# The second layer's cross attention computed in strips of 32 rows, with scores produced directly in the transposed layout

## The chip, the cores and the metric

The kernel runs on the 8 cores of one Trainium2 chip. Each core computes a part of the same network without talking to the others. The metric is the time of the slowest core in microseconds of the device; a median is taken over runs. Each core has a matrix engine (TensorE, in the profile PE and, for its weight loads, PEld), a vector engine (VectorE, DVE), an activation engine (ScalarE, ACT), a general one (POOL) and a queue that starts transfers (SP).

## The reference, cut to what matters

The network is a decoder of two layers: self attention, cross attention, experts; differential attention, cross attention, experts; a normalisation behind each. The change touches the second cross attention alone (x1 in the kernel): 16 heads of 8 columns, 128 queries to a core, and 320 keys, of which 64 are context and 256 the tokens of the sequence. Key 0 does not go through the softmax.

```python
q = x @ Wq.T
k = jnp.concatenate([x_text @ Wk.T, x @ Wk.T], axis=1)
v = jnp.concatenate([x_text @ Wv.T, x @ Wv.T], axis=1)
...
scores = jnp.einsum('bhnd,bhkd->bhnk', q, k) / jnp.sqrt(jnp.float32(d))
first = jnp.tanh(gate) * jnp.ones_like(scores[..., :1])
rest = jax.nn.softmax(scores[..., 1:], axis=-1)
attn = jnp.concatenate([first, rest], axis=-1)
out = jnp.einsum('bhnk,bhkd->bhnd', attn, v)
```

## The kernel before, in words

All data are float32; a float32 product appears in the trace as two matmul pieces, each with its weight load, a transposition as one piece. `ORDER` is one list of steps, and each engine runs through it and does its own part of every step, in that order. Steps wait for each other with semaphores. `Banks` hands out the eight PSUM banks of 512 columns: a step takes the next bank of its own pool (`SCORES`, `TURNS`, `REST`, `YS`, ...), and TensorE waits until the bank's last user has been read (`free`); readers wait for `full`. Since an engine works in order, such a wait holds all that is behind it.

In the stage that is changed the normalised tokens X are transposed into XC (`x1_turn`), together with the context: 319 columns. `x1_query` and `x1_keys` project all 16 heads at once, in one product each. A head is then picked out of the 128 rows by a mask: `mask_` multiplies the negated query with a column that is 1 in the head's 8 rows and 0 elsewhere, into QB. For each head s:

- `scores`: TensorE multiplies the masked query with the keys, 128 queries x 319 keys.
- `exps`: VectorE takes the row minimum of the negated scores (L1166); ScalarE does the exponential with that minimum as bias into PR (L894).
- `turn`: TensorE turns the probabilities in three transposes (L566), and VectorE (even heads, L1187) or ScalarE (odd heads, L868) copies them to PT.
- `values`, once for four heads: 12 products whose outputs go to four strips of 32 rows of one bank. The values' layout has 8 columns of values and 24 of ones for each head, so the same product gives the sum of the exponentials.

`attention` lays these out in rounds, with scores one head ahead and turns two heads behind. Then `x1_back` transposes heads 0 to 11 and, later, 12 to 15; `x1_heads` divides by the sums and adds the first key's part; the normalisation, the output product and the experts follow.

The first layer's self attention (a0) uses the same functions `scores`, `exps`, `turn`, `values`. The differential attention (d1) works otherwise: its heads lie in strips of 32 rows, `d1_up` makes scores only for their maxima (reduced by VectorE, L1195), `d1_top_turn` and `d1_top_add` put minus the maximum into an additional row of the query, and `d1_down` makes the scores again, turned, so that ScalarE's exponential (L947) writes the layout that the values need. `stay_busy` and `d1_fill` are products without use.

Of the kernel before, what the change touches and what calls it, by code (L numbers as in the profile page):

```python
# [31 lines left out]
P = 128  # L32
# [85 lines left out]
def d1_rounds():  # L118
# [6 lines left out]
    between[-3] += [("d1_fill", 3)]  # L125
    between[-2] += [("d1_fill", 3)]
    between[-1] += [("d1_top_turn", 0), ("d1_fill", 2)]
# [11 lines left out]
    return steps  # L139

# [41 lines left out]
def order():  # L182
# [18 lines left out]
    yield ("x1_keys",)  # L201
    yield ("x1_values",)
    yield from first_masks("x1")
    rounds = attention("x1", H, FIRST_MASKS)
    rounds[2].insert(0, ("x1_valued",))
    for r in rounds:
        yield from r[:-1] if r[-1] == ("values", "x1", G4 - 1) else r
    yield ("x1_back", 0)
    yield ("values", "x1", G4 - 1)
# [82 lines left out]
X1_VALUES = (5, 6, 7)  # L292
# [13 lines left out]
def decoder(nc, I, out):  # L306
    with ExitStack() as ctx:
# [88 lines left out]
        x1_keys = sb("x1_keys", [P, X1K])  # L396
# [17 lines left out]
        x1_spare = sb("x1_spare", [P, 2, X1K], BF16)  # L414
# [9 lines left out]
        padded = sem("padded")  # L424
# [50 lines left out]
        def probs(kind, s, qt):  # L475

            return PR[:, s % RING, qt * T:(qt + 1) * T]

# [27 lines left out]
        def _(pe):  # L506
# [35 lines left out]
            def scores(kind, s):  # L542
                if s == 0:
                    banks.await_read(pe, {"a0": "a0_k", "x1": "x1_k"}[kind])
# [5 lines left out]
                if kind == "a0":  # L550
                    for tt in range(QT):
                        last = mm(PS[:, i, tt * T:(tt + 1) * T], QB[:, s, tt * P:(tt + 1) * P], k_all[:, 0, :])
                else:
                    last = mm(PS[:, i, 0:X1K], QB[:, s, 0:P], x1_keys[:, :])
                last.then_inc(banks.full[i], 1)

            def turn(kind, s):
                if kind == "a0":
                    pe.wait_ge(arrived["second"], N_IN)
                    pe.wait_ge(probs_new, s + 1)  # L560
                else:
                    banks.await_read(pe, ("a", kind, s))
                i = banks.take(pe, ("t", kind, s), TURNS)
                if kind == "x1":
                    for kb in range(X1B):
                        last = pe.transpose(PS[:, i, kb * P:(kb + 1) * P], PR[:, s % RING, kb * P:(kb + 1) * P], ident)  # L566
                else:
                    for kt in range(QT):
                        for qt in range(QT):
                            last = pe.transpose(PS[:, i, kt * T + qt * P:kt * T + (qt + 1) * P],  # L570
                                                probs(kind, s, qt)[:, kt * P:(kt + 1) * P], ident)
                last.then_inc(banks.full[i], 1)

            def values(kind, g):
                for j in range(G4):
                    banks.await_read(pe, ("t", kind, G4 * g + j))
# [150 lines left out]
            def d1_fill(n):  # L727
# [69 lines left out]
            def x1_keys_():  # L797
                banks.await_read(pe, ("x1_x", 1))
                i = banks.take(pe, "x1_k", TURNS)
                mm(PS[:, i, 0:X1K], V["x1_wk"], XC[:, 0:X1K]).then_inc(banks.full[i], 1)  # L800
# [43 lines left out]
            def f1_down(e):  # L844
                banks.await_read(pe, ("f1_h", e))
                i = banks.take(pe, ("f1_y", e), YS)
                for t in range(HH):
# [7 lines left out]
                    "d1_project": d1_project, "d1_out": d1_out, "d1_up": d1_up, "d1_down": d1_down, "d1_fill": d1_fill, "d1_top_turn": d1_top_turn,  # L855
                    "d1_values": d1_values, "d1_back": d1_back, "d1_on_turn": d1_on_turn, "x1_context": x1_context, "x1_turn": x1_turn,
                    "x1_query": x1_query, "x1_keys": x1_keys_, "x1_values": x1_values, "x1_weights": x1_weights, "x1_back": x1_back,
# [7 lines left out]
        def _(act):  # L865
# [13 lines left out]
            def exps(kind, s):  # L879
                if kind == "a0":  # L880

                    banks.await_read(act, ("a", kind, s))
                    for qt in range(QT):
                        last = act.activation(probs(kind, s, qt), probs(kind, s, qt), ACT.Exp, scale=-1.0,  # L884
                                              bias=least[:, s, qt, 0:1], accum_out=sums[:, s, qt, 0:1])
                    last.then_inc(exp_new, 1)
                else:
                    if s == 0:
                        act.wait_ge(padded, 1)
                    if s >= RING:  # L890
                        banks.await_full(act, ("t", kind, s - RING))
                    i = banks.await_full(act, ("a", kind, s))
                    act.wait_ge(least_new, s + 1)
                    act.activation(PR[:, s % RING, 0:X1K], PS[:, i, 0:X1K], ACT.Exp, scale=-1.0,  # L894
# [667 lines left out]
```

## Time and profile before

| | us |
|---|---|
| median of 3 runs | 202.19 (201.73 to 202.27) |
| the profiled execution, its own time | 202.18 |
| its span on the slowest core (core 6) | 200.4 |
| spans of the other cores | 196.1 to 199.8 |
| TensorE busy with products | 173.4 (87%) |
| TensorE busy with weight loads | 129.5 (65%) |
| VectorE busy | 119.4 (60%) |
| ScalarE busy | 84.8 (42%) |
| POOL busy | 45.1 (22%) |

The span runs from the first to the last instruction of the core; the time of an execution includes what lies around it. Products are pipelined, so a product's record is longer than its place in the stream, and a busy TensorE is not one at its peak. The profile also lists the clock that was granted to TensorE, as a share of 2.4 GHz: 1.00 or, at 1.2 GHz, 0.50.

### The profile page before, as it was taken

To read this page: it belongs to the slowest core of one execution; us is meant where nothing else is said; L and a number is where in the kernel's file an instruction comes from. 1 tells how busy PE (TensorE), PEld (TensorE's weight loads), DVE (VectorE), ACT (ScalarE), POOL (GpSimd) and SP (SyncE) were. 2 spreads that over 40 slices of the span, in tenths; PEclk is the share of its full clock that TensorE was granted. 3 is DMA by queue.
4 is the path that set the end of the run, shared out by engine and by line. 5 is a ranking of instruction groups with operands and counts; after the bars stand their busy time and mean duration, and the time that the engine had idled before them with its cause. 6 is when DMAs were issued, how large, how long until landed. Compare 5 with 4: busy or idle time off the path is not lost.

```text
span 200.4 us, 4314 instructions; the slowest of 8 cores (196.1 to 200.4 us)
## 1 busy us (share of the span) xinstructions
PE 173.4 (87%) x1578; PEld 129.5 (65%) x1578; DVE 119.4 (60%) x408; ACT 84.8 (42%) x207; POOL 45.1 (22%) x67
## 2 busy tenths in 40 slices
PE   7859989969799898998999999948799988689991
PEld 7648767746589896987555343312696666468891
DVE  0487998844783676553886686402256966443743
ACT  2165888680438522404006546580102555515230
POOL 8185591101101012694900000000022000011001
PEclk9999999999999999999988999995579999999998
DMA  6704641059400000000000000000000000000000
GB/s 193 201 0 141 284 160 61 3 177 395 151 0 5 0 0 3 0 3 2 3 0 0 5 0 0 0 5 0 0 0 0 0 3 0 5 0 0 0 3 13
DMA packets 1284, 9.11 MB, mean 45 GB/s; under 512 B 240, under 2 KB 496, under 8 KB 752
## 3 DMA queue, kind: packets, MB, share of 16 engines
q1 hardware_dynamic: 1264, 8.84, 13.2%
q8 instruction: 13, 0.21, 0.5%
q14 instruction: 7, 0.06, 0.1%
HBM read 8.77 MB, written 0.07 MB: 44 GB/s over the span
## 4 chain that ended last, share of the span: by engine, by line
PE 52%; issue 14%; DVE 13%; ACT 7%; POOL 6%; DMA 4%; SPq 0%; POOLq 0%; DVEq 0%; ACTq 0%
PE PS L508 43%; DMA of_third<-in_third 4%; PE PS L570 3%; POOL QB L1044 2%; PE PS L566 2%; ACT PR L884 2%; PE PS L763 2%; POOL QB L1049 2%; DVE PR L1158 1%; DVE QB L1297 1%; ACT PT L868 1%; DVE acc L1348 1%; PE PS L741 1%; DVE x_mx L1300 1%; PE PS L521 1%
## 5 line engine op out<-in xcount | busy, mean ns | idle before, releaser
L508 PE MATMUL PS<-of_second 128*128 128x128 f32 x184 | 26.5, 294 | 2.2 <-DVEq L1216 1.1
L508 PEld LDWEIGHTS PS<-of_second 128*128 128x128 f32 x184 | 24.1, 207 | 5.3 <-DVEq L1299 2.1
L1195 DVE TENSOR_REDUCE d_top<-PS 128x2 f32<-128x512 f32 x32 | 20.4, 687 | 6.6 <-PE PS L508 6.2
L1055 POOL TENSOR_TENSOR rstd<-ve,neghalf 128x1 f32<-128x1 f32 x9 | 5.0, 557 | 82.6 <-DVE ve L1239 82.6
L508 PE MATMUL PS<-QB,d_k 32*128 32x512 f32 x64 | 20.5, 685 | 0.3 <-DVE d_top L1195 0.3
L508 PE MATMUL PS<-QB,d_qs 32*128 32x512 f32 x64 | 20.6, 673 | 0.0
L884 ACT ACTIVATE PR<-PR,least 128x256 f32<-128x256 f32 x32 | 16.0, 501 | 9.2 <-DVE least L1158 9.1
L508 PE MATMUL PS<-k_all,QB 128*128 128x256 f32 x64 | 16.4, 387 | 3.0 <-POOL QB L1035 2.1
L947 ACT ACTIVATE PR<-PS 128x512 f32<-128x512 f32 x16 | 9.0, 597 | 16.2 <-PE PS L508 16.0
L508 PEld LDWEIGHTS PS<-k_all,QB 128*128 128x128 f32 x64 | 11.1, 190 | 5.1 <-POOL QB L1035 2.5
L868 ACT COPY PT<-PS 128x512 f32<-128x512 f32 (+1 forms) x24 | 13.0, 540 | 2.6 <-PE PS L566 1.5
L1176 DVE TENSOR_SCALAR PR<-PR,recip 128x256 f32<-128x256 f32 x32 | 13.3, 456 | 0.6
L1059 POOL TENSOR_TENSOR rstd<-ve,neghalf 128x2 f32<-128x2 f32 x2 | 1.4, 712 | 48.7 <-DVE ve L1255 48.7
L1035 POOL TENSOR_SCALAR QB<-q_neg,of_first 128x256 f32<-128x256 f32 x13 | 12.0, 942 | 0.0
L1158 DVE CUSTOM_DVE_ANT_0 PR<-PS,bias_neg 128x256 f32<-128x256 f32 x32 | 12.0, 419 | 0.1
L570 PE MATMUL PS<-of_second,PR 128*128 128x128 f32 x64 | 9.8, 276 | 2.2 <-issue 1.2
L508 PE MATMUL PS<-x_keys,QB 128*128 128x319 f32 x32 | 11.4, 449 | 0.3 <-DVE QB L1149 0.2
L508 PEld LDWEIGHTS PS<-QB,d_qs 32*128 32x128 f32 x64 | 7.3, 196 | 5.9 <-issue 5.1
L894 ACT ACTIVATE PR<-PS,least 128x319 f32<-128x319 f32 x16 | 8.5, 532 | 6.0 <-DVE least L1166 5.9
L947 ACT ACTIVATE PT<-PS 128x512 f32<-128x512 f32 x16 | 8.6, 599 | 5.1 <-PE PS L508 5.1
L570 PEld LDWEIGHTS PS<-of_second,PR 128*128 128x128 f32 x64 | 7.4, 140 | 4.7 <-issue 3.8
L508 PEld LDWEIGHTS PS<-QB,d_k 32*128 32x128 f32 x64 | 7.3, 197 | 4.1 <-DVE QB L1202 2.3
(209 smaller groups left out, 332.9 us busy)
## 6 DMA issues: line engine op xcount, KB each, us to landing
of_sixth<-in_sixth SPq DMA_DIRECT2D x1, 3456.0 KB, 12.5
of_fourth<-in_fourth SPq DMA_DIRECT2D x1, 2056.0 KB, 8.3
of_fifth<-in_fifth SPq DMA_DIRECT2D x1, 1057.0 KB, 4.8
of_third<-in_third SPq DMA_DIRECT2D x1, 1025.0 KB, 9.0
of_first<-in_first SPq DMA_DIRECT2D x1, 586.0 KB, 4.3
of_second<-in_second SPq DMA_DIRECT2D x1, 320.0 KB, 4.8
d_w<-in_fifth SPq DMA_DIRECT2D x16, 4.0 KB
out<-X SPq DMA_DIRECT2D x1, 64.0 KB, 1.6
```

Of the source, the lines that this page charges most:

```text
L508: return pe.matmul(o, l, r, start=start, stop=stop, skip_group_check=True)
L566: last = pe.transpose(PS[:, i, kb * P:(kb + 1) * P], PR[:, s % RING, kb * P:(kb + 1) * P], ident)
L570: last = pe.transpose(PS[:, i, kt * T + qt * P:kt * T + (qt + 1) * P], probs(kind, s, qt)[:, kt * P:(kt + 1) * P], ident)
L868: act.copy(dst, src(i)).then_inc(banks.free[i], 1)
L884: last = act.activation(probs(kind, s, qt), probs(kind, s, qt), ACT.Exp, scale=-1.0, bias=least[:, s, qt, 0:1], accum_out=sums[:, s, qt, 0:1])
L894: act.activation(PR[:, s % RING, 0:X1K], PS[:, i, 0:X1K], ACT.Exp, scale=-1.0, bias=least[:, s, 0, 0:1]).then_inc(banks.free[i], 1)
L947: act.activation(d1_probs(g, kt, i), PS[:, k, :], ACT.Exp).then_inc(banks.free[k], 1)
L1035: pool.tensor_scalar(QB[:, s, :], q_neg[:, 0, :], mask[:, m:m + 1], None, ALU.mult).then_inc(masked_p, 1)
L1055: pool.tensor_tensor(rstd[:, q:q + 1], ve[:, q:q + 1], neghalf[:, :], ALU.pow).then_inc(rstd_new, 1)
L1158: last = dve.tensor_tensor_reduce(out=probs(kind, s, qt), in0=PS[:, i, qt * T:(qt + 1) * T], in1=bias_neg[:, qt, :], scale=1.0, scalar=HIG ...
L1176: last = dve.tensor_scalar(probs(kind, s, qt), probs(kind, s, qt), recip[:, s, qt, 0:1], None, ALU.mult)
L1195: dve.tensor_reduce(d1_top[:, g % 2, qt, :, at:at + 1].rearrange("p j w -> p (j w)"), PS[:, k, :].rearrange("p (j t) -> p j t", j=2), AX.X ...
```

## The change

The second cross attention takes the form of the differential attention.

- `x1_query` and `x1_keys` project each head into its own strip of 32 rows: 16 products with 8 columns of weights for the query, 16 for the keys in four banks. VectorE scales the query; ScalarE (`x1_keys`) multiplies the keys by `x1_rows[:, 0:1]` (1 in the 8 rows of a head) and adds `x1_rows[:, 1:2]` (-1 in the row behind them).
- `x1_up(n)`: scores of head n from 32 rows, 319 columns; VectorE takes the maximum into x1_top.
- `x1_top_turn(g)`, `x1_top_add(g)`: once for four heads the maxima are transposed and added to the query, as a ninth row.
- `x1_down(n)`: three products of 128 columns make the turned scores less the maximum; ScalarE's exponential writes them for `values` (into PR for heads 0 to 7, PT for 8 to 15).
- Masks, transposes of probabilities and their copies are gone. `values` uses 63 rows in the last of its three blocks. The copies of the value projection go from VectorE to ScalarE.
- The steps' order is written out by `x1_rounds`. POOL clears x1_top and the padding of the keys after the differential projections; the clearing of PR's padding goes. Three small operations are added on VectorE at the masks.

```diff
+def x1_rounds():
+    up, down = [("x1_up", n) for n in range(H)], [("x1_down", n) for n in range(H)]
+    steps = [("x1_keys", 0), ("x1_keys", 1)] + up[0:4] + [("x1_keys", 2), ("x1_keys", 3), ("fill", 2)] + up[4:8]
+    steps += [("x1_top_turn", 0), ("x1_top_add", 0), ("x1_values",), ("x1_valued",)]
+    for q in range(4):
+        steps += [up[8 + 2 * q], down[2 * q], up[9 + 2 * q], down[2 * q + 1]]
+        steps += {0: [("x1_top_turn", 1), ("x1_top_add", 1)], 1: [("fill", 1)],
+                  2: [("values", "x1", 0), ("x1_top_turn", 2), ("x1_top_add", 2)], 3: []}[q]
+    steps += down[8:12] + [("x1_top_turn", 3), ("x1_top_add", 3), ("values", "x1", 1)] + down[12:16]
+    return steps + [("values", "x1", 2), ("x1_back", 0), ("values", "x1", 3)]
...
-X1_VALUES = (5, 6, 7)
+X1_VALUES, X1_KEYS, X1_TURN = (5, 6, 7), (3, 4, 5, 7), (6,)
+X1_UP = ((0, 1, 2, 3, 4, 7), (0, 1, 2))
+X1_DOWN = ((3, 4, 7), (0, 1, 2, 3, 4, 7))
...
+        def x1_probs(h):
+            return (PR, PT)[h // RING][:, h % RING, 0:X1B * P]
...
@@ TensorE
                     for kb in range(X1B):
+                        n = min(P, X1K - kb * P)
                         for j in range(G4):
                             s = G4 * g + j
-                            last = mm(PS[STRIP * j:STRIP * (j + 1), i, 0:P], x1_vals[:, kb, s, :],
-                                      PT[:, s % RING, kb * P:(kb + 1) * P], kb == 0, kb == X1B - 1)
+                            last = mm(PS[STRIP * j:STRIP * (j + 1), i, 0:P], x1_vals[0:n, kb, s, :],
+                                      x1_probs(s)[0:n, kb * P:(kb + 1) * P], kb == 0, kb == X1B - 1)
...
             def x1_query():
                 banks.await_read(pe, ("x1_x", 0))
-                i = banks.take(pe, "x1_q", REST)
-                mm(PS[:, i, 0:P], V["x1_wq"], XC[:, TC - 1:TC - 1 + P]).then_inc(banks.full[i], 1)
+                k = banks.take(pe, "x1_q", X1_TURN)
+                for g in range(G4):
+                    for i in range(G4):
+                        h = G4 * g + i
+                        last = mm(PS[STRIP * i:STRIP * i + HD, k, g * P:(g + 1) * P], V["x1_wq"][:, HD * h:HD * (h + 1)],
+                                  XC[:, TC - 1:TC - 1 + P])
+                last.then_inc(banks.full[k], 1)
...
+            def x1_keys(g):
                 banks.await_read(pe, ("x1_x", 1))
+                k = banks.take(pe, ("x1_k", g), X1_KEYS)
+                for i in range(G4):
+                    h = G4 * g + i
+                    last = mm(PS[STRIP * i:STRIP * i + HD, k, 0:X1K], V["x1_wk"][:, HD * h:HD * (h + 1)], XC[:, 0:X1K])
+                last.then_inc(banks.full[k], 1)
+
+            def x1_up(n):
+                g, i = divmod(n, G4)
+                if n == 0:
+                    pe.wait_ge(x1_ready, 1)
+                if i == 0:
+                    banks.await_read(pe, ("x1_k", g))
+                k = banks.take(pe, ("u1", n), X1_UP[n >= 2 * G4])
+                rows = slice(STRIP * i, STRIP * (i + 1))
+                mm(PS[:, k, 0:X1K], x1_q[rows, g, :], x1_k[rows, g, 0:X1K]).then_inc(banks.full[k], 1)
+
+            def x1_top_turn(g):
+                for n in range(G4 * g, G4 * (g + 1)):
+                    banks.await_read(pe, ("u1", n))
+                i = banks.take(pe, ("m1", g), X1_TURN)
+                pe.transpose(PS[:, i, 0:P], x1_top[:, g, :], ident).then_inc(banks.full[i], 1)
+
+            def x1_down(n):
+                g, i = n // G4, (n + 2) % G4
+                banks.await_read(pe, ("m1", g))
+                k = banks.take(pe, ("l1", "x1", G4 * g + i), X1_DOWN[n >= 2 * G4])
+                rows = slice(STRIP * i, STRIP * (i + 1))
+                for kb in range(X1B):
+                    last = mm(PS[:, k, kb * P:(kb + 1) * P], x1_k[rows, g, kb * P:(kb + 1) * P], x1_qm[rows, g, :])
+                last.then_inc(banks.full[k], 1)
...
@@ ScalarE
+            def x1_down(n):
+                h = G4 * (n // G4) + (n + 2) % G4
+                i = banks.await_full(act, ("l1", "x1", h))
+                act.activation(x1_probs(h), PS[:, i, 0:X1B * P], ACT.Exp).then_inc(banks.free[i], 1)
...
@@ POOL, in d1_projected
+                if q == 1:
+                    banks.await_full(pool, ("x0_o", 1))
+                    pool.memset(x1_k[:, :, X1K:X1B * P], 0.0)
+                    pool.memset(x1_top[:, :, :], 0.0).then_inc(x1_cleared, 1)
...
@@ VectorE, in d1_masks_
+                dve.tensor_copy(x1_rows[:, 0:1], d1_only[:, 0:1])
+                dve.tensor_scalar(x1_rows[:, 1:2], d1_only[:, 1:2], -1.0, None, ALU.mult)
+                link(dve.tensor_scalar(x1_rows[:, 2:3], d1_only[:, 0:1], SCALE, None, ALU.mult))
...
+            def x1_up(n):
+                g, i = divmod(n, G4)
+                if n == 0:
+                    dve.wait_ge(x1_cleared, 1)
+                k = banks.await_full(dve, ("u1", n))
+                at = STRIP * i + HD
+                dve.tensor_reduce(x1_top[:, g, at:at + 1], PS[:, k, 0:X1K], AX.X, ALU.max).then_inc(banks.free[k], 1)
+
+            def x1_top_add(g):
+                i = banks.await_full(dve, ("m1", g))
+                dve.tensor_tensor(x1_qm[:, g, :], PS[:, i, 0:P], x1_q[:, g, :], ALU.add).then_inc(banks.free[i], 1)
```

## Rows read from the trace of the kernel before

**Rows 1.** The cores: span and mean granted clock.

```profile
core 0: 196.1 us, clock 0.991
...
core 6: 200.4 us, clock 0.955
```

**Rows 2.** Windows, core 6: busy time by engine, granted clock, DMA share, GB/s.

```profile
105.00:108.00 3.00, 3.00 (x18) 2.18 (x14) 1.88 (x4) 2.14 (x4) 0.00 (x0) 0.64 0.00 0
135.00:138.00 3.00, 2.95 (x16) 1.31 (x20) 1.00 (x4) 0.00 (x0) 0.00 (x0) 0.50 0.00 0
144.00:147.00 3.00, 3.00 (x16) 3.00 (x15) 0.77 (x5) 0.48 (x2) 0.00 (x0) 0.50 0.00 0
150.00:153.00 3.00, 2.80 (x21) 2.33 (x21) 1.22 (x5) 0.82 (x3) 1.31 (x3) 1.00 0.00 0
```

**Rows 3.** The chain of waits in the stage: start, duration, what.

```profile
157.59 0.54 PE PS L508 x2
...
171.59 0.90 PE PS L508 x24
```

**Rows 4.** Groups of the stage, 150.5 to 178.5: busy, mean ns, idle before.

```profile
L508 PE MATMUL PS<-x_keys,QB 128*128 128x319 f32 x32 | 11.4, 449 | 0.3 <-DVE QB L1149 0.2
L894 ACT ACTIVATE PR<-PS,least 128x319 f32<-128x319 f32 x16 | 8.5, 532 | 6.0 <-DVE least L1166 5.9
L566 PE MATMUL PS<-of_second,PR 128*128 128x128 f32 x48 | 7.8, 274 | 0.5 <-ACT PT L868 0.5
L1166 DVE CUSTOM_DVE_ANT_0 x_spare<-PS,shift 128x319 bf16<-128x319 f32 x16 | 7.7, 486 | 2.4 <-PE PS L508 2.4
...
L1187 DVE COPY PT<-PS 128x384 f32<-128x384 f32 x8 | 4.5, 558 | 3.8 <-PE PS L566 3.5
```

**Rows 5.** The timeline of the stage: start, duration, instructions, idle before.

```profile
151.66 1.00 PE L508 MATMUL PS<-XC,of_fifth 128*128 128x128 f32 x4 [0.20 <-ACT XC L868]
...
153.19 1.87 PE L508 MATMUL PS<-x_keys,QB 128*128 128x319 f32 x6
154.02 0.49 DVE L1166 CUSTOM_DVE_ANT_0 x_spare<-PS,shift 128x319 bf16<-128x319 f32 x1 [0.47 <-PE PS L508]
...
176.09 0.27 ACT L868 COPY x_or<-PS 128x128 f32<-128x128 f32 x1 [1.28 <-PE PS L508]
```

**Rows 6.** The timeline of the differential attention, core 6.

```profile
91.30 1.94 PE L508 MATMUL PS<-d_xT,of_fifth 128*16 128x128 f32 x64 [0.40 <-issue]
92.53 0.81 DVE L1370 TENSOR_SCALAR d_k<-PS,d_rows 128x512 f32<-128x512 f32 x1 [2.01 <-PE PS L508]
94.70 1.14 PE L508 MATMUL PS<-QB,d_qs 32*128 32x512 f32 x8
95.86 5.47 DVE L1195 TENSOR_REDUCE d_top<-PS 128x2 f32<-128x512 f32 x9 [1.58 <-PE PS L508]
...
110.45 0.18 PEld L508 LDWEIGHTS PS<-QB,d_qs 32*128 32x128 f32 x1
110.54 0.18 PEld L508 LDWEIGHTS PS<-QB,d_qs 32*128 32x128 f32 x1
...
113.58 1.07 PE L508 MATMUL PS<-PR,d_vals 128*32 128x512 f32 x8
```

**Rows 7.** The same third product of that batch on core 0.

```profile
108.83 0.18 PEld L508 LDWEIGHTS PS<-QB,d_qs 32*128 32x128 f32 x1
```

**Rows 8.** Two forms by line: min/median/max ns, first and last start.

```profile
L947 ACT ACTIVATE PR<-PS x16: 591/597/603, 105.2 to 128.2; 128x512 f32<-128x512 f32 x16
...
L1202 DVE TENSOR_TENSOR QB<-PS,QB x4: 691/692/692, 101.7 to 128.1; 128x512 f32<-128x512 f32 x4
```

**Rows 9.** The timeline around the masks.

```profile
66.96 0.16 DVE L1334 TENSOR_TENSOR gt<-top 128x1 f32<-128x1 f32 x1
...
67.70 0.23 ACT L928 ACTIVATE gt<-gt 128x1 f32<-128x1 f32 x1
...
68.06 0.29 DVE L1384 TENSOR_TENSOR x_v<-PS,x_rs 128x128 f32<-128x128 f32 x1 [0.95 <-ACT x_rs L963]
```

More of the change, by code:

```diff
@@ L200, in order @@
     yield ("x1_query",)
[L201 to L209, printed above, removed]
+    yield from x1_rounds()
     yield ("x1_heads", 0)
@@ L549, in scores @@
                 i = banks.take(pe, ("a", kind, s), SCORES)
[L550 to L554, printed above, removed]
+                for tt in range(QT):
+                    last = mm(PS[:, i, tt * T:(tt + 1) * T], QB[:, s, tt * P:(tt + 1) * P], k_all[:, 0, :])
                 last.then_inc(banks.full[i], 1)
             def turn(kind, s):
[L558 to L562, printed above, removed]
-                i = banks.take(pe, ("t", kind, s), TURNS)
[L564 to L571, printed above, removed]
+                pe.wait_ge(arrived["second"], N_IN)
+                pe.wait_ge(probs_new, s + 1)
+                i = banks.take(pe, ("t", kind, s), TURNS)
+                for kt in range(QT):
+                    for qt in range(QT):
+                        last = pe.transpose(PS[:, i, kt * T + qt * P:kt * T + (qt + 1) * P],
+                                            probs(kind, s, qt)[:, kt * P:(kt + 1) * P], ident)
                 last.then_inc(banks.full[i], 1)
@@ L879, in exps @@
             def exps(kind, s):
[L880 to L894, printed above, removed]
-                                   bias=least[:, s, 0, 0:1]).then_inc(banks.free[i], 1)
+                banks.await_read(act, ("a", kind, s))
@@ L897, in turn @@
+                for qt in range(QT):
+                    last = act.activation(probs(kind, s, qt), probs(kind, s, qt), ACT.Exp, scale=-1.0,
+                                          bias=least[:, s, qt, 0:1], accum_out=sums[:, s, qt, 0:1])
+                last.then_inc(exp_new, 1)
             def turn(kind, s):
-                if turned_by_vector(kind, s):
-                    return
                 if s >= RING:
                     banks.await_full(act, ("o", kind, (s - RING) // G4))
-                w = turned_columns(kind)
@@ L905, in values, with x1_valued @@
+            def x1_valued():
+                for kb in range(X1B):
+                    copy_out(("x1_v", kb), x1_vals[:, kb, :, 0:HD],
+                             lambda i: PS[:, i, 0:D].rearrange("p (h d) -> p h d", d=HD))
             def values(kind, g):
@@ L1395, in x1_query @@
                 i = banks.await_full(dve, "x1_q")
-                link(dve.tensor_scalar(q_neg[:, 0, 0:P], PS[:, i, 0:P], -SCALE, None, ALU.mult))
+                link(dve.tensor_scalar(x1_q[:, :, :], PS[:, i, :].rearrange("p (g t) -> p g t", t=P), x1_rows[:, 2:3],
+                                       None, ALU.mult))
                 dve.sem_inc(banks.free[i], 1)
-            def x1_valued():
-                dve.wait_ge(zeroed, 3)
-                for kb in range(X1B):
-                    i = banks.await_full(dve, ("x1_v", kb))
-                    dve.tensor_copy(x1_vals[:, kb, :, 0:HD], heads(PS[:, i, 0:D])).then_inc(banks.free[i], 1)
+                dve.sem_inc(x1_ready, 1)
+            def x1_up(n):
[8 more added lines that the diff above has]
+                dve.tensor_tensor(x1_qm[:, g, :], PS[:, i, 0:P], x1_q[:, g, :], ALU.add).then_inc(banks.free[i], 1)
             def x1_heads(n):
```

87 lines of the change are left out of this document (33 added, 54 removed).

## The prediction

> **What bounds the kernel now.** I read the cores first [rows 1]. The page is of core 6, the slowest at 200.4 us; the program's own time in that execution is 202.18 us, so 1.8 us lie around the span, and 202.18 stands beside a median of 202.19 for the three runs. Core 0 needs 196.1 us for the same instructions. The difference is TensorE's clock: the windows of core 6 [rows 2] show the clock at half (1.2 of 2.4 GHz) between 135 and 138 us and partly there at 105 to 108, while the stretch that the change rewrites, 150 us onward, shows 1.00. So the change is costed at full clock, and the slowest core is taken to stay the one with the long spell of half clock ahead of the stage.
>
> The chain of waits in the stage [rows 3] is mostly TensorE: scores 0.54 us a head and three transposes behind them, over and over, broken by an eviction of VectorE whenever a group of four heads is to be multiplied with the values, which takes 0.90, and by evictions of ScalarE at the end. The groups of the stage [rows 4] say why: TensorE does 16 score products of 319 columns (each in two pieces, so x32) and 48 transposes, and 48 value products; VectorE 16 minima, 16 masks and 8 copies of turned probabilities; ScalarE 16 exponentials and the other 8 copies. The stage runs from the query product at 151.66 us to the last copy of the values' output at 176.09 us [rows 5]: 24.43 us. Nothing behind that copy changes (the transposition of heads 12 to 15, the normalisation, the experts). The forecast is thus the new place of this one copy.
>
> **What goes and comes, by engine.** TensorE loses 16 products of 0.54 and 48 transposes whose 7.8 us busy overlap. It gains 16 score products that use 32 rows of the array, 48 products of 128 columns with 32 rows (three a head, "down"), 4 transposes, and 15 small products in query and keys. VectorE: 7.7 us of minima, 4.5 of copies and the masks go [rows 4]; 16 reductions take their place. A reduction of 512 columns comes every 5.47/9 = 0.608 us [rows 6]; 193 columns fewer at the 1.04 ns a column between its PSUM operations of 128 and 512 columns (0.29 and 0.692 [rows 8, 9]) are 0.20, so 0.41 us each, 6.6 in all, with four adds of 0.29. ScalarE: 16 exponentials of 384 columns. The forms with 319 and 512 columns take 0.532 and 0.597 [rows 4, 8], so 0.53 to 0.56; VectorE's reductions come 0.08 sooner than their duration of 0.687, and I take 0.11 to 0.15 for ScalarE, so one exponential every 0.42. Eight copies go. Both engines get lighter; the question is TensorE and the waits.
>
> **What a 32-row product costs.** In the first differential-attention groups four products of 512 columns, eight pieces, took 1.14 us together [rows 6]; one alone would take 0.54 x 512/319 = 0.87. So four strips run side by side. For 319 columns I take 0.83 us from start to reader (153.19 to 154.02 [rows 5]) whether one or four. A piece of 128 columns takes 0.54/2 x 128/319 = 0.11; a down of six is 0.66 plus a tail of 0.2, 0.88. That a third product gets in ahead of the first one's second piece is in the rows: in a mixed batch that begins at 110.44 the third product's first weights come at 110.45, the second weights of the first at 110.54. How a run of six pieces on one strip behaves no row shows. Bounds: nothing (all side by side), and five of six pieces (0.55) before the next product starts. I take 0.3 us between starts, nearer to the first, since 24 value pieces and their loads take 0.90 us [rows 3], 0.037 for a piece and its load, so the twelve instructions of a down need some 0.2, and its waits add to that.
>
> **The opening, moved by hand.** Query: 16 column products. The same form for the differential keys gave its reader the result 1.23 us after the start (91.30 to 92.53) and VectorE needed 0.81 to scale 512 columns [rows 6]: scaled at 151.66 + 1.23 + 0.81 = 153.70. Keys, four products of 319 on four column strips: 1.07 x 319/512 = 0.7 a group [rows 6], the next 0.55 later; ScalarE scales each in about 0.5 (0.532 for the exponential of the same 319 columns): groups 0 and 1 read at 153.9 and 154.4. Scores 0 to 3 start at 153.95, are seen at 154.8, reduced by 156.5. Keys 2 and 3 run meanwhile and are read at 155.9 and 156.4. The filling products wait for bank 5, that is for keys 2 (155.9); score 5 waits for bank 7, keys 3 (156.4). Scores 4 to 7 start at 156.45, and their reductions end at 159.0. The add of the first maxima is queued behind them on VectorE: 159.0 to 159.3. The second product of the value projection needs its bank 6, so TensorE stands from about 157.5 to 159.35, and the first mixed batch (two up, two down) starts at 159.9. Here the new form is late by its own waits: the old one had its first scores at 153.19.
>
> **The middle.** Batch A 159.9; top transposition; batch B 161.1 (up needs bank 0, reduced by 161.3); batch C 162.65, after the reduction of head 10 frees bank 2; values of group 0 at 163.5 (0.90 us to the reader [rows 3], about 0.8 until TensorE goes on); second top transposition; batch D 164.6. Heads 14 and 15 are reduced at 165.85 and 166.3 and free banks 0 and 1, for which downs 8 and 9 wait: downs 8 to 11 at 166.0, 166.35, 166.65, 166.95. Last top transposition 167.75, values of group 1 167.95, downs 12 to 15 from 168.8, 0.3 apart, seen from 169.7. ScalarE: exponentials 8 to 11 till 168.7, copy of group 1, 12 to 15 at 169.7, 170.1, 170.5, 170.9, ending 171.4, then the copy of group 2 till 171.7, which is queued behind them. TensorE turns groups 0 to 2 (0.35), multiplies group 3 at 172.1, copy at 173.0. Against 176.09 that is 3.1 us sooner: 202.18 - 3.1 = 199.1 us.
>
> Both ends: with all strips side by side the batches shorten by about 0.2 and the last group by 0.3, the copy comes at 171.9, with 0.38 instead of 0.42 us between exponentials some 0.3 sooner, 4.5 us gained, 197.7. The other end is below.
>
> Costed at nothing: the three small VectorE operations at the masks (three of about 0.17, 0.5 us) sit ahead of the router's choice that ends at 67.12; ScalarE reads that at 67.70, and VectorE idles 0.95 us before 68.06 [rows 9]. Without that cover 0.5 us. The two clears on POOL are queued behind its masks of the differential projections and ahead of the first normalisation of the stage in which x1 is fed, a whole attention later; the padding memset leaves its queue. The last value products now use 63 rows, a form no row shows: nothing at best, at most one more tail inside each group. The tail is what a group of four products of 512 columns needs beyond its stream (1.07 us [rows 6] against 0.87), 0.2, and two groups lie on the path: 0.4 at most, inside the range.
>
> **Rivals.** (1) Six pieces of a down hold the queue, so that each following product starts 0.55 to 0.6 us later, not 0.3. Four batches with two downs and two groups with four have about ten such steps on the path: 10 x 0.3 = 3.0 us back, 202.1 us. For it: no row has more than two pieces in a row on one strip. Against it: pieces of other strips overtake. It decides sign from 0.6 us a down upward. The Trainium skill (TensorE: Matmul & The Clock Gate, Part 3, "What overlaps and what doesn't") states that matmuls start and end in strict program order; by that rule the eight pieces at 94.70 would have needed five times 0.43, 2.1 us, and the trace's 1.14 disagrees.
>
> (2) The clock drops for a short spell in the thinner opening or middle. TensorE streams there some 60% of the time, as in the differential attention, where core 6 had such a spell (105 to 108 [rows 2]) and core 0 had not; its batch at 110.45 comes 1.6 us after the same batch of core 0 at 108.83 [rows 7], which bounds the spell's price: 199.1 + 1.5 = 200.6 us. It only counts on the slowest core, as the fastest have 4 us to spare.
>
> (3) The other side: a long spell through the batches from 159.9 to 172. TensorE has some 9.5 us of stream in these 12.1 (four batches of 0.95, two groups of four at 1.6, four of values 0.75), all doubled at 1.2 GHz, less 2.6 of slack. A spell of 6 us costs 4.0 or so, 203.1 us; it decides from about 5 us, where it eats the 3.1. For it: core 6 shows half clock at 135 to 138 and still at 144 to 147 [rows 2], before the stage. Against: the largest idle stretch in the new stage is 1.9 us, and the old stage begins at 1.00.
>
> **How the numbers follow.** The forecast with its own range, 197.7 to 200.2, has 0.60; rival 2 (200.6) 0.13; rival 1 (202.1) 0.17; rival 3 (203.1 and more) 0.10. A change of under 0.3% (0.6 us) can't be told from none. Faster: the first two and a little of rival 1, 0.75; same: most of rival 1, 0.14; slower: rival 3 and a piece of rival 1, 0.11. The range for 8 in 10 goes from 197.6 to 202.4 us: about 0.05 below, 0.12 above.
>
> **What would show it.** Right: the last copy of the values' output about 21.3 us after the query product; VectorE's reductions at 0.41 apart and under 8 us in all; an idle TensorE of about 1.9 us ahead of the second value projection; two downs of a batch ending within 0.4 us of each other; the clock at 1.00 through the stage; the time behind that copy as before. Wrong: downs ending 0.6 us apart (rival 1), half clock in the windows of the stage (rivals 2 and 3), or an opening longer than 8.2 us.

## The result

The changed kernel takes 211.72 us (median of four runs, 210.99 to 212.65), the kernel before 202.05 (201.73 to 202.27): a ratio of 1.050, 95% interval 1.046 to 1.055. The forecast was 199.1, range 197.6 to 202.4, and missed on the wrong side. Of the 47 executions of the kernel before that ran beside the experiments, three took 213 to 217 us, each with four neighbouring cores (0 to 3 or 4 to 7) at a mean clock of 0.80 to 0.91; they are left out of all ratios.

The profiled execution took 211.64 us; its slowest core is now core 2, at a clock of 0.900 where [rows 1] had 0.955 as the lowest:

```profile
core 0: 206.6 us, clock 0.922
...
core 2: 209.8 us, clock 0.900
...
core 7: 201.7 us, clock 0.949
```

The windows of core 2 (columns as in [rows 2]) say where:

```profile
152.00:160.00 8.00, 6.36 (x78) 3.05 (x67) 4.30 (x10) 2.73 (x6) 0.00 (x0) 1.00 0.01 2
160.00:185.00 25.00, 24.07 (x218) 18.11 (x218) 5.50 (x14) 9.33 (x22) 0.00 (x0) 0.52 0.01 1
185.00:188.00 3.00, 2.73 (x12) 2.33 (x12) 1.19 (x6) 0.53 (x2) 0.56 (x1) 0.50 0.00 0
188.00:208.00 20.00, 16.46 (x133) 15.32 (x133) 10.86 (x40) 5.23 (x14) 1.11 (x2) 0.99 0.01 1
```

TensorE goes to half clock just before 161 us and stays there for some 27 us; between 160 and 185 it is busy 24.07 of 25 us: from its row this is an engine with hardly a pause, and the only sign of trouble is the column 0.52. In the kernel before no core was below 1.00 between 150 and 190 us; here all eight were. Three (0, 2, 3) fell 9 to 10 us after the query product with which the stage begins, right behind the idle 1.36 us shown below; five fell about 18 us after it, in or behind downs 8 to 11.

The timeline of the stage on core 2 (start, duration, instructions, idle before), against [rows 5]:

```profile
151.40 2.14 PE L521 MATMUL PS<-XC,of_fifth 128*8 128x128 f32 x48
...
159.40 0.71 PE L521 MATMUL PS<-of_fifth,XC 128*128 128x128 f32 x4 [1.36 <-DVE QB L1433]
160.04 1.50 PE L521 MATMUL PS<-QB 32*128 32x319 f32 x16
...
161.87 2.25 PE L521 MATMUL PS<-QB 32*128 32x319 f32 x16
...
176.99 3.42 PE L521 MATMUL PS<-QB 32*128 32x128 f32 x24
...
184.53 0.27 ACT L906 COPY x_or<-PS 128x128 f32<-128x128 f32 x1 [2.19 <-PE PS L521]
```

From query to last copy 33.13 us, against 24.43: 8.7 us more. Behind the copy 25.3 us, against 24.3 (the filling products there still run at half clock), ahead of the query 0.3 less: together the 9.4 us between the spans of 209.8 and 200.4.

In the chain of waits of the kernel before, one of whose blocks is the 0.90 us of [rows 3], VectorE or ScalarE stood ahead of each group of value products. On core 2 the chain now stays on TensorE from 159.40 us to the last copy at 184.53, but for one reduction of 0.50 us:

```profile
157.47 1.68 DVE QB L1429 x4
159.40 2.14 PE PS L521 x15
161.94 6.68 PE PS L521 x50
...
171.03 0.50 DVE QB L1429
...
175.46 6.54 PE PS L521 x70
```

Core 7 kept 1.00 until nearly 168 us and so shows the new stage as the prediction had drawn it, at full clock:

```profile
149.12 2.14 PE L521 MATMUL PS<-XC,of_fifth 128*8 128x128 f32 x48
151.50 0.82 PE L521 MATMUL PS<-QB 32*128 32x319 f32 x8 [0.24 <-DVEq L1421]
...
157.11 0.71 PE L521 MATMUL PS<-of_fifth,XC 128*128 128x128 f32 x4 [1.36 <-DVE QB L1433]
157.76 1.27 PE L521 MATMUL PS<-QB 32*128 32x319 f32 x16
...
159.22 1.27 PE L521 MATMUL PS<-QB 32*128 32x319 f32 x16
...
163.23 1.27 PE L521 MATMUL PS<-QB 32*128 32x319 f32 x16
165.10 1.89 PE L521 MATMUL PS<-QB 32*128 32x128 f32 x24 [0.59 <-DVE QB L1429]
...
168.33 3.42 PE L521 MATMUL PS<-QB 32*128 32x128 f32 x24
```

Batches A, B and D are the rows at 157.76, 159.22 and 163.23, downs 8 to 11 that at 165.10. The groups of core 7 from 148.5 to 167 us answer [rows 4]: the reductions are what was forecast, and an exponential is a little shorter (0.488 us, 0.53 to 0.56 forecast).

```profile
L1429 DVE TENSOR_REDUCE QB<-PS 128x1 f32<-128x319 f32 x16 | 6.9, 484 | 5.5 <-PE PS L521 5.5
...
L932 ACT ACTIVATE PR<-PS 128x384 f32<-128x384 f32 x8 | 3.5, 488 | 2.8 <-PE PS L521 2.8
```

### The profile page after: what moved, and what is told of

It reads as the page before. It is cut to its first block, busy times and chain, and to the rows that moved or that the text cites. A ratio compares the mean times of both kernels' runs of the same rounds, so it can differ in the third digit from the quotient of the medians.

```text
span 209.8 us, 4475 instructions; the slowest of 8 cores (201.7 to 209.8 us)
## 1 busy us (share of the span) xinstructions
PE 183.6 (88%) x1696; PEld 136.3 (65%) x1696; DVE 113.0 (54%) x372; ACT 84.6 (40%) x205; POOL 45.3 (22%) x68
## 4 chain that ended last, share of the span: by engine, by line
PE 57%; issue 13%; DVE 11%; ACT 6%; POOL 6%; DMA 5%; SPq 0%; POOLq 0%; DVEq 0%; ACTq 0%
PE PS L521 49%; DMA of_third<-in_third 5%; PE PS L573 3%; POOL QB L1083 2%; ACT PR L920 2%; POOL QB L1088 1%; PE PS L767 1%; DVE PR L1197 1%; DVE QB L1319 1%; DVE acc L1370 1%; PE PS L745 1%; PE PS L534 1%; DVE QB L1429 1%; DVE x_mx L1322 1%; DVE X L1265 1%
## 5 line engine op out<-in xcount | busy, mean ns | idle before, releaser
L521 PE MATMUL PS<-of_second 128*128 128x128 f32 x190 | 28.8, 302 | 2.2 <-DVEq L1238 1.1
L521 PEld LDWEIGHTS PS<-of_second 128*128 128x128 f32 x190 | 25.9, 213 | 6.1 <-DVEq L1321 2.1
L521 PE MATMUL PS<-k_all,QB 128*128 128x256 f32 x64 | 17.7, 411 | 3.9 <-POOL QB L1074 3.0
L521 PE MATMUL PS<-QB,d_k 32*128 32x512 f32 x64 | 19.2, 631 | 0.3 <-DVE d_top L1217 0.3
L521 PE MATMUL PS<-QB,d_qs 32*128 32x512 f32 x64 | 19.3, 630 | 0.0
L521 PE MATMUL PS<-QB 32*128 32x128 f32 (+1 forms) x128 | 16.8, 471 | 0.7 <-DVE QB L1429 0.5
L521 PEld LDWEIGHTS PS<-k_all,QB 128*128 128x128 f32 x64 | 12.0, 204 | 6.3 <-POOL QB L1074 3.4
L521 PEld LDWEIGHTS PS<-QB 32*128 32x128 f32 x128 | 14.1, 286 | 2.8 <-issue 1.8
L1429 DVE TENSOR_REDUCE QB<-PS 128x1 f32<-128x319 f32 x16 | 7.2, 486 | 8.3 <-PE PS L521 7.9
L906 ACT COPY PT<-PS 128x512 f32<-128x512 f32 x16 | 9.2, 574 | 3.3 <-PE PS L573 3.2
```

The source lines that it names most:

```text
L521: return pe.matmul(o, l, r, start=start, stop=stop, skip_group_check=True)
L906: act.copy(dst, src(i)).then_inc(banks.free[i], 1)
L1429: dve.tensor_reduce(x1_top[:, g, at:at + 1], PS[:, k, 0:X1K], AX.X, ALU.max).then_inc(banks.free[k], 1)
```

## The experiments

A spell of half clock also pulls down the mean clock of its core, which is recorded for every execution. A core that keeps full clock in this stage has mostly 0.96 to 0.99, one that falls in the middle of it 0.90 to 0.957. The last column counts the cores of all executions below 0.955; by it the count of the profiled execution is carried to the others. It is a rough measure. Falls at 18 us stand at 0.955 to 0.957 in the profiles of e5 and after_again, and cores without a fall in the stage at 0.952 in e9 and 0.953 in e6_again. With 0.957 as the bound the changed kernel would have 47 of 48 and 48 of 48, e5 8 of 40, e8 4 of 80, e3 19 of 40 and the kernel before 15 of 376, and the other experiments would keep their counts.

| kernel | median us (range) | ratio to before | cores below 0.955 |
|---|---|---|---|
| kernel before, beside all experiments | 201.38 to 201.77 in four groups (199.03 to 216.61) | 1 | 13 of 376 |
| changed kernel, first time | 211.72 (210.99 to 212.65) | 1.046 to 1.055 | 42 of 48 |
| after_again | 210.33 (208.84 to 212.27) | 1.040 to 1.055 | 41 of 48 |
| e1_fills | 204.09 (203.19 to 204.64) | 1.007 to 1.019 | 0 of 32 |
| e2_rows128 | 207.50 (207.2 to 208.7) | 1.027 to 1.037 | 0 of 32 |
| e3_bank2 | 203.65 (202.85 to 210.63) | none | 18 of 40 |
| e4_side | 203.79 (202.1 to 206.64) | none | 11 of 40 |
| e5_fill32 | 204.02 (203.14 to 206.25) | 1.009 to 1.028 | 3 of 40 |
| e6_both | 198.26 (198.23 to 198.96) | 0.979 to 0.993 | 0 of 32 |
| e6_again | 198.66 (197.28 to 199.12) | 0.981 to 0.991 | 1 of 48 |
| e7_bothfill | 198.66 (197.05 to 200.5) | 0.979 to 0.992 | 1 of 32 |
| e8_bank2_fill3 | 200.22 (198.59 to 208.56) | 0.990 to 0.997 | 2 of 80 |
| e9_bank2_fours | 199.07 (197.41 to 201.65) | 0.977 to 0.990 | 3 of 32 |
| e10_best | 198.40 (196.97 to 198.84) | 0.981 to 0.991 | 1 of 48 |
| e11_bank2_fill3n | 202.89 (200.19 to 210.36) | none | 3 of 32 |
| e12_before32 | 216.17 (214.39 to 217.3) | 1.070 to 1.082 | 29 of 32 |
| e13_best2 | 198.20 (197.24 to 200.36) | 0.979 to 0.989 | 0 of 48 |

(Ratios are 95% intervals, "none" where too few executions could be compared. Of the 13 cores of the kernel before, 12 are in the three executions of 213 to 217 us.)

### Which work lets the clock fall: e12_before32

This run came last but decides most. In the kernel before, each head's queries are masked to its own 8 rows, so the score product may as well read only the 32 rows that hold them:

```diff
-last = mm(PS[:, i, 0:X1K], QB[:, s, 0:P], x1_keys[:, :])
+rows = slice(STRIP * (s // G4), STRIP * (s // G4 + 1))
+last = mm(PS[:, i, 0:X1K], QB[rows, s, 0:P], x1_keys[rows, :])
```

> The kernel before, with each of its 16 score products of 319 columns reading the 32 rows that hold its head (the other rows are masked to zero anyway) instead of all 128; the result and the order are the same, and consecutive heads lie mostly on the same strip, so nothing runs side by side. Nothing is left out. Theory A (32-row products are what the clock does not count as work): half clock in the stage on several cores, 203 us and more. Theory B (rows do not matter, only waits and how TensorE's stream is broken up): 1.00 on all cores in the stage and 201 to 202 us, no change; the 48 transposes on 128 rows keep it up in either case to a part, so a weak fall would not decide.

216.17 us, 14 us more than before, from 16 products with the same columns, number and order. On core 2 the stage, from its query to its last copy, takes 38.83 us, against 24.43. The windows of core 6 of the kernel before and of core 2 of this one, the first line of each over the six us in which the stage begins:

```profile
151.00:157.00 6.00, 5.48 (x26) 3.69 (x25) 4.04 (x19) 2.53 (x6) 0.84 (x2) 1.00 0.00 0
156.00:176.00 20.00, 16.66 (x172) 11.98 (x170) 12.97 (x49) 10.92 (x26) 0.00 (x0) 1.00 0.01 2
```

```profile
147.00:153.00 6.00, 5.62 (x24) 3.35 (x24) 4.06 (x18) 2.50 (x6) 0.62 (x2) 1.00 0.00 0
155.00:159.00 4.00, 4.00 (x11) 2.00 (x10) 1.85 (x7) 1.26 (x3) 0.00 (x0) 0.50 0.02 4
...
175.00:179.00 4.00, 4.00 (x11) 1.95 (x10) 1.46 (x5) 1.05 (x3) 0.00 (x0) 0.50 0.01 2
```

The kernel before idles 3.3 of 20 us and keeps 1.00. This one is busy 5.62 of the 6 us ahead of its fall, the kernel before 5.48 of the same 6, and at half clock it does not idle at all. The fall comes on all eight cores, 5 to 6.5 us into the stage. Its timeline shows the first products at the old speed and one at the new:

```profile
149.00 1.87 PE L508 MATMUL PS<-x_keys,QB 32*128 32x319 f32 x6
...
155.97 1.43 PE L508 MATMUL PS<-x_keys,QB 32*128 32x319 f32 x2
```

So putting these 16 products on 32 rows brings the fall by itself (theory A), with waits no longer than before and no lower busy share. It also makes TensorE change between 32-row and 128-row products at every head, since the transposes stay on 128 rows; whether the rows or these changes count, the run does not separate.

### The changed kernel on another chip: after_again

> The changed kernel itself, nothing altered, on the chip and beside the kernels of this group. With one strip product after another and the 1.4 us wait, the clock fell on all eight cores in the profile read so far; with the wait gone it fell on five of eight. If the fall is a property of the kernel, at least six of eight cores fall again and the time is 206 to 213 us; if it was a property of that one execution or chip, the time is below 203 us in most executions.

210.33 us, all eight cores fell in the profiled execution (four at 9 to 10 us, four at about 18 us into the stage): a property of the kernel, not of one chip or execution. (The text on record has five of eight for e3; its profile shows four.)

### More work for TensorE: e1_fills, e5_fill32, e2_rows128

```diff
-steps += [("x1_top_turn", 0), ("x1_top_add", 0), ("x1_values",), ("x1_valued",)]
+steps += [("fill", 6), ("x1_top_turn", 0), ("x1_top_add", 0), ("x1_values",), ("x1_valued",)]
...
-steps += {0: [("x1_top_turn", 1), ("x1_top_add", 1)], 1: [("fill", 1)],
+steps += {0: [("fill", 3), ("x1_top_turn", 1), ("x1_top_add", 1)], 1: [("fill", 3)],
```

(and three in bank 5 or 6 behind C, D, downs 8 to 11 and 12 to 15; counted, they are 23 more, not 24)

> The changed kernel with 24 more filling products on all 128 rows in the new stage (6 before the first top transposition, 3 after each mixed batch, 3 after each group of four downs); nothing is left out. Theory (the score products on 32 rows with few waits between them let the granted clock fall, full-array work keeps it up): the clock stays at 1.00 through the stage on all or nearly all cores, the stage from query to last copy takes about 22.5 us and some 1.5 of filling, and the time is 201 to 203 us. Rival (the waits of TensorE, above all the 1.4 us ahead of the second value projection, let it fall; other products don't matter): still 0.50 in the stage and 211 to 214 us.

The clock came out as the theory had it, no core of 32 fell. The size did not: 204.09. On core 2 of its profile the six pieces of three filling products read

```profile
157.68 0.94 PE L522 MATMUL PS<-of_second 128*128 128x128 f32 x6
```

and the next transposition comes 0.77 us after their start, so each costs 0.26 to 0.3 us, not the 0.11 of a single piece; 23 of them are 6 us. The stage took 27.63 us, 4.0 more than the 23.6 that it would take at full clock without them (worked out below); the rest lay in waits. About 24.0 had been forecast.

e5 has the same with `mm(PS[:, i, 0:P], ident[0:32, :], ident[0:32, :])`:

> The kernel with 23 more filling products at the same places as in e1_fills, but each on 32 rows of the array (rows 0 to 31 of the identity) instead of 128; nothing of the computation is left out. Theory (what keeps the clock up is work on all 128 rows): the clock falls to 0.50 in the stage on most cores, as without them, and the time is 212 to 218 us. Rival (TensorE only has to be kept from idling, with whatever product): 1.00 on nearly all cores and 202 to 205 us, as with fills of 128 rows.

The rival was right: 204.02 us, one of eight cores fell in the profile (at 18.5 us), and 3 to 8 of 40 in all, by the two bounds. More 32-row work kept the clock up on most cores, if less surely than 128-row work (0 of 32). The two kernels are not equally long: on cores that keep the clock this stage takes 24.66 us, 3.0 less than in e1, as the 32-row filling products run partly beside the products of other strips. So the equal medians hide a shorter stage with some falls. By itself this run would have said that rows hardly matter; e12 says that they do. Both together fit a sum in which a wait and a narrow product each weigh against the clock; that is argued from the two, not shown.

e2 makes ups and downs read `rows = slice(0, P)`:

> The changed kernel with each up and each down on all 128 rows instead of 32: a score is then the sum over the four heads of its strips, and the exponential takes a thousandth of it, so the output is not the reference's; instructions, order and waits are the same. Nothing runs side by side any more: 16 x 0.54 and 16 x 0.66 us of scores, at full clock a stage of 27 to 28 us. Theory (32-row products let the clock fall): 1.00 throughout and 205 to 207 us, faster than the changed kernel although TensorE has more than twice the stream. Rival (waits, or a thermal or electrical budget spent by a busier array): 0.50 from about 160 us and 220 us or more.

207.50 us, no core of 32 fell, as the theory had it; the stage took 31.2 us, where 27 to 28 had been forecast. But it is weaker evidence than intended: its ups are longer, so the wait ahead of the second value projection shrank from 1.36 to 0.45 us, and the rows were not the only change. That is why e12 was built.

### Taking away the waits and the strip runs: e3, e4, e6

e3 has `X1_VALUES = (5, 2, 7)` for `(5, 6, 7)`; e4 takes the pieces of a batch's two downs, or of a group's four, in turn (`at` holds their strips and banks):

```diff
-rows = slice(STRIP * i, STRIP * (i + 1))
 for kb in range(X1B):
-    last = mm(PS[:, k, kb * P:(kb + 1) * P], x1_k[rows, g, kb * P:(kb + 1) * P], x1_qm[rows, g, :])
+    for i, k in at:
+        rows = slice(STRIP * i, STRIP * (i + 1))
+        last = mm(PS[:, k, kb * P:(kb + 1) * P], x1_k[rows, g, kb * P:(kb + 1) * P], x1_qm[rows, g, :])
```

> The changed kernel with the second of the three value projections in bank 2 instead of bank 6, so that it does not wait for the add of the first maxima; nothing is left out. Theory: the idle 1.4 us shrinks to under 0.6 and the first mixed batch comes 0.5 to 1.0 us sooner, but the clock falls all the same: 210 to 211.5 us. Rival (that wait is what lets the clock fall): 1.00 throughout and 199 to 201 us.

> The changed kernel with the 128-column pieces of a batch's two downs taken in turn (and of a group's four), so that neighbouring pieces are on different strips; nothing is left out. Theory: four downs take about 1.0 us at full clock (24 pieces as in a value group) instead of 1.9, and at half clock 2.0 instead of 3.4; the clock still falls, perhaps sooner, and the time is 206 to 210 us. Rival (the queue is held by loads and waits, not by strips): four downs still 1.8 us or more, time 211 to 213 us.

Both came to better than their theory, neither to the rival: 203.65 and 203.79 us. The profile of e3: no fall at 10 us any more, four of eight cores fall at 16 to 18. That of e4, where the 1.36 us wait is still there: two cores fall at 10, none at 16 to 19, two for a short 3.5 us at 23, behind the last copy. A core of e3 that kept its clock:

```profile
147.60 2.14 PE L521 MATMUL PS<-XC,of_fifth 128*8 128x128 f32 x48
...
155.49 1.37 PE L521 MATMUL PS<-QB 32*128 32x319 f32 x16
...
162.93 1.89 PE L521 MATMUL PS<-QB 32*128 32x128 f32 x24 [0.59 <-DVE QB L1429]
...
165.94 1.92 PE L521 MATMUL PS<-QB 32*128 32x128 f32 x24
...
170.56 0.27 ACT L906 COPY x_or<-PS 128x128 f32<-128x128 f32 x1 [1.43 <-PE PS L521]
```

and the same four downs in e4 on core 0:

```profile
163.35 0.95 PE L521 MATMUL PS<-QB 32*128 32x128 f32 x24 [1.05 <-ACT PR L937]
```

24 pieces take 0.95 us side by side and 1.89 strip after strip. The Trainium skill (TensorE: Matmul & The Clock Gate, Part 3, What overlaps and what doesn't) has weight loads overlap with running products only when their row groups differ; the trace agrees.

> e3_bank2 and e4_side in one: the second value projection in bank 2, and the 128-column pieces of neighbouring downs in turn; nothing is left out. Theory: on cores that keep the clock the stage (first copy of the turned tile to the last copy of the values' output) takes about 22 us, against 24.8 before, 23.4 with e3 alone and 22.6 with e4 alone; some cores still fall to 0.50 and the slowest core gives 201 to 207 us. Rival (the shorter waits are enough for the clock): 1.00 on all cores and 197 to 199 us.

The rival again: 198.26 us, a gain of 1.4% on the kernel before. In its profile one core of eight falls, at 22 us, just behind the last copy, for some 4 us; in the stage none does. On core 1:

```profile
147.62 2.14 PE L521 MATMUL PS<-XC,of_fifth 128*8 128x128 f32 x48
...
155.50 1.15 PE L521 MATMUL PS<-QB 32*128 32x319 f32 x16
...
162.92 0.95 PE L521 MATMUL PS<-QB 32*128 32x128 f32 x24 [1.05 <-ACT PR L937]
...
169.19 0.27 ACT L910 COPY x_or<-PS 128x128 f32<-128x128 f32 x1 [1.43 <-PE PS L521]
```

21.57 us from query to last copy. Run once more beside e10:

> The kernel of e6_both again, unchanged, beside the one above. If its clock is kept by its form and not by chance, at least seven of eight cores keep 1.00 through the stage once more, and the time is 198.0 to 199.0 us, about 1.4% under the kernel before.

198.66 us. No profiled core falls at the two old places; two of eight, one more than expected, have the short fall at 22 us.

### Wait or strip run at the second place: e8, e9, e11

e8 is e3 with `3: [("fill", 3, 6)]` behind batch D; e9 is e3 with the downs of a group of four side by side; e11 is e8 with the three filling products on 32 rows.

> e3_bank2 with three filling products on all 128 rows behind the last mixed batch, where TensorE waits 0.6 us ahead of downs 8 to 11; nothing is left out. The downs still run one after the other. Four of the eight cores of e3 fell to half clock 16 to 18 us into the stage, from those downs on. Theory A (the idle wait ahead of them is what lets the clock fall): 1.00 on at least seven of eight cores, 199.5 to 201 us. Theory B (the run of 24 pieces one strip after the other, 1.9 us, does it): about four of eight cores fall again, 202 to 206 us.

> e3_bank2 with the pieces of downs 8 to 11 and of 12 to 15 taken in turn over the four strips; the mixed batches stay strip after strip, the 0.6 us wait ahead of downs 8 to 11 stays or grows to 1.0, and nothing is left out. Theory B (the run on one strip after the other lets the clock fall): 1.00 on at least seven of eight cores, stage about 22 us, 198 to 199.5 us. Theory A (the wait does): about half of the cores fall, 201 to 205 us.

The place is that of downs 8 to 11. Core 4 of e3, which falls there, and the same 4 us on core 6 of e8 and core 0 of e9:

```profile
163.00:167.00 4.00, 4.00 (x44) 3.14 (x46) 0.29 (x1) 1.96 (x4) 0.00 (x0) 0.54 0.00 0
...
163.00:167.00 4.00, 4.00 (x62) 3.24 (x63) 0.29 (x1) 1.90 (x5) 0.00 (x0) 1.00 0.00 0
...
163.00:167.00 4.00, 4.00 (x99) 2.67 (x95) 0.29 (x1) 3.01 (x9) 0.00 (x0) 1.00 0.01 4
```

and what stands there in e8 (core 6, no wait, the strip run left) and in e9 (core 1, the wait left, no strip run):

```profile
162.29 0.94 PE L521 MATMUL PS<-of_second 128*128 128x128 f32 x6
163.15 1.92 PE L521 MATMUL PS<-QB 32*128 32x128 f32 x24
...
167.44 0.95 PE L521 MATMUL PS<-QB 32*128 32x128 f32 x24 [0.72 <-ACT PR L937]
```

Both theories forecast their own run rightly and the other's wrongly: e8 has 200.22 us and no fall in the profile, e9 has 199.07 and no fall at 16 to 19 us, though three of its eight cores have the short fall at 22. Either cure is nearly enough, so neither the wait nor the strip run alone explains the falls of e3 at this place; for nearly every core it takes both. e8's cure is not complete: in two of ten executions one core fell and gave 207.5 and 208.6 us.

> e8_bank2_fill3 with its three filling products ahead of downs 8 to 11 on 32 rows instead of 128; nothing is left out. Theory (what counts is that TensorE streams in the 0.6 us wait, with whatever product): 1.00 through the stage on at least seven of eight cores, 199.5 to 201 us. Rival (32-row products count for little): three or more of eight cores fall to 0.50 at 16 to 19 us into the stage, 202 to 206 us.

All eight profiled cores held the clock, but two other executions had falls and 204.05 and 210.36 us. 3 of 32 against 2 of 80 does not tell 32-row from 128-row filling.

### Towards a better kernel: e7, e10, e13

e7 is e6 with six filling products, e10 is e6 with downs 8 to 11 in banks 0, 1, 2, 7, e13 is e10 with three filling products ahead of downs 8 to 11 and two ahead of the transposition of groups 0 to 2, both in waits.

> e6_both with 6 filling products on all 128 rows: one after the value projections, one after the first mixed batch, three ahead of downs 8 to 11 where TensorE waits 1.05 us for bank 0, one after downs 12 to 15; nothing is left out. At 0.29 us a filling product some 0.9 us of them lie on the path. Theory: they keep the clock at 1.00 on most cores, stage about 22.8 us, 197.5 to 200.5 us. Rival (so few are too few, the 23 of e1_fills are needed): half the cores fall and 203 to 206 us.

> e6_both with downs 8 to 11 in banks 0, 1, 2 and 7 instead of 0, 1, 2 and 3; bank 3 still waits for the exponential of down 6 while bank 7 held down 5, one exponential (0.4 us) sooner. Nothing is left out. Theory: the wait of 1.05 us ahead of these downs shrinks by 0.3 to 0.4, the last copy comes as much sooner or a little less, and the time is 197.7 to 198.3 us. Rival (ScalarE's exponentials, 0.4 us each, set the end of the stage): no change against e6_both, 198.1 to 198.6 us.

> e10_best with five filling products on 128 rows placed only where TensorE waits: three ahead of downs 8 to 11 (0.98 us of wait) and two ahead of the transposition of groups 0 to 2 (0.57 us of wait); nothing is left out. Two of eight cores of e10_best had a short half clock 22 us into the stage, which costs each 0.9 us. Theory: no core falls in the stage, the stage stays at 21.8 us, 197 to 198.3 us. Rival (the fills reach beyond the waits): stage 22.2 or more and 198.3 to 199 us.

198.66, 198.40 and 198.20 us: inside each other's intervals. The six filling products of e7 lay in waits almost wholly (a stage of 21.56 us, against 21.49 on most cores of e6; 22.8 had been forecast). In e10 the wait only passed from ScalarE (1.05 us) to VectorE's last reduction (0.98), as the rival had it. No core of the profile of e13 has the short fall at 22 us, which two had in e10; e7's has none either. The other executions can't be told by their mean clock, which such a short fall hardly moves. The filling products of e13 lie in the waits:

```profile
161.39 0.94 PE L521 MATMUL PS<-of_second 128*128 128x128 f32 x6
162.45 0.95 PE L521 MATMUL PS<-QB 32*128 32x128 f32 x24
```

Downs 8 to 11 start 15.16 us after the query at 147.29, in e10 15.16 as well. All three beat the kernel before, by 1.4 to 1.6% in the middle of their intervals, none of which reaches 1.

## Why the prediction was wrong

The step that failed is the sentence "so the change is costed at full clock". It rested on the old stage's 1.00 and on "the largest idle stretch in the new stage is 1.9 us". The old stage had 1.00 with products on all 128 rows; nothing in its rows spoke for 32-row ones, and two groups of rows, read together, could have been a warning: the half clock of core 6 at 105 to 108 [rows 2] lies in the differential attention, whose score products have 32 rows [rows 6]. The prediction used it to price a spell, not to ask what brings one. What the runs showed in its place: half clock in the stage on all eight cores of both profiles of the changed kernel, and 14 us lost in e12 by 16 products on 32 rows.

Rival 3 had the mechanism's outcome with a chance of 0.10, and its price was short by far. It took a spell of 6 us for 4.0. (The terms that it adds up for TensorE's stream, four batches of 0.95, two groups of 1.6 and four of 0.75, make 10.0 us, not 9.5. Elsewhere it names 15 small products more in query and keys together; they are 15 in each. Neither changes the forecast.) The spell on core 2 is some 27 us: 33.13 us of stage against 23.6 at full clock (below) and 1.0 behind it, 10.5 us.

The terms of the forecast at full clock, one by one:

- **Opening.** 8.24 us forecast from query to batch A, 8.64 measured (149.12 to 157.76); the idle time is 1.36 us, 1.9 forecast.
- **Batches.** A to D 4.7 us forecast, 5.47 measured: a batch takes 1.27 us.
- **Wait ahead of downs 8 to 11.** D to downs 1.4 forecast, 1.87 measured.
- **Starts of downs.** 0.3 us apart forecast; four downs took 1.89, which with 0.88 for a single one is some 0.33 for each next (an estimate). Rival 1 (0.55 to 0.6) did not come.
- **Downs 8 to downs 12.** 2.8 forecast, 3.01 in e3 at full clock (162.93 to 165.94). **Downs 12 to last copy**: 4.2 forecast, 4.62 in e3.
- **VectorE and ScalarE.** 16 reductions at 0.484 us each, four in 1.68; 0.40 apart (0.41 forecast); exponentials at 0.488, four in 1.64, 0.38 apart (0.42 forecast, 0.38 as the lower bound).
- **Small operations at the masks, clears, 63 rows.** The stretch from x0's first biased scores to the first differential keys takes 32.0 us on core 0 in e12, which has the old code there, and 32.0 in e6 with the new: nothing, as forecast. Values took 1.00 us a group, 0.86 in the old form: 0.14 each, inside the bound.

The five stretches are 0.40, 0.77, 0.47, 0.21 and 0.42 over, 2.3 us: at full clock the stage would take 21.3 + 2.3 = 23.6 us and the gain be 0.8, not 3.1. This is put together from core 7 and from e3, not measured in one piece; e3, with a shorter opening, has 170.56 - 147.60 = 22.96. So even without the clock the time would have come out near 201.4. e6 shows that the 3.1 were there for a slightly different form: 21.57 us, 2.9 gained on [rows 5].

The Trainium skill (TensorE: Matmul & The Clock Gate, Part 1, What's actually happening) has the clock set by how busy the engine has been of late. By the busy column that rule would leave e12 at the time of the kernel before; the trace disagrees, as e12 was busy 5.62 of 6 us ahead of its fall and the kernel before, which kept 1.00, 5.48 of 6 and then 16.66 of 20, and the measurement decides.

What stays open is how the chip weighs narrow products, several side by side, and waits against each other: e12 falls with waits no longer than before, e5 mostly holds with still more 32-row pieces. Whether the rows themselves count or TensorE's changes between 32-row and 128-row products is open too, and so is what brings the short falls behind the stage.

## What to carry over

Ahead of a change that makes TensorE's products narrower, ask whether the clock survives it, and price the fall as TensorE at half clock from there to the end of the stage, not as a short spell. A stage that is busy 96% in the profile may be the one that is slow: read the granted clock of every core beside the busy time. And where a run of narrow products stood behind a wait, taking away either one cured nearly all of the falls here; pieces of different strips side by side give time as well.

## What the runs showed that was not expected

Sixteen products on 32 rows instead of 128, with nothing else changed in the program, cost 14 us of 202. With that, TensorE idle for 17% of the stage kept full clock (kernel before, 16.66 of 20 us busy) where TensorE at 94% busy lost it (e12, 5.62 of 6). A filling product of 128 columns on 128 rows costs 0.26 to 0.3 us, more than two pieces of 0.11; 23 of them lengthened the stage by 4.0 us, and on 32 rows by some 1.1. And a half-clock spell, once begun, lasted until the filling products behind the stage on every core of the changed kernel, though TensorE was busy 24.07 of 25 us on core 2.
